# A 30-step recurrence on one Trainium2 chip: its bias inside centred weights in place of a matmul, one power for two groups, and an order in pairs of groups on every engine

## The chip, the cores and the metric

The program runs on all 8 cores of one Trainium2 chip. Each core has its own share of the batch and the cores exchange nothing in the part that changes. The metric is device time in microseconds (us) of the slowest core. The engines of a core are named PE (TensorE, matrix products; PEld is its loading of weights), DVE (VectorE), ACT (ScalarE), POOL (GpSimd) and SP (SyncE). Each engine runs its own instructions in the order in which they were written; between engines, an instruction waits on a semaphore until it has reached a count. The matmuls write into PSUM, which PE, DVE and ACT reach; POOL works on SBUF alone.

## The reference, cut to what matters

Four blocks are added to `x` one after the other. The change touches the second, a step that is applied 30 times to rows of 128 numbers:

```python
def _L0_ffn_ref(x, ln_w, ln_b, W, b):
    def _layernorm(x, w, bias):
        mu = jnp.mean(x, axis=-1, keepdims=True)
        var = jnp.mean(jnp.square(x - mu), axis=-1, keepdims=True)
        return (x - mu) * jax.lax.rsqrt(var + EPS) * w + bias
    def step(h, _):
        h = h + 0.01 * jnp.tanh(h)
        h = h * jax.nn.sigmoid(h)
        h = _layernorm(h, ln_w, ln_b)
        h = jnp.einsum('bsc,dc->bsd', h, W) + b
        return (h, None)
    x, _ = jax.lax.scan(step, x, None, length=30)
    return x
...
x = x + _L0_gnn_ref(_layernorm(x), adj, ...)
x = x + _L0_ffn_ref(_layernorm(x), ...)
x = x + _L1_gnn_ref(_layernorm(x), adj, ...)
x = x + _L1_ffn_ref(_layernorm(x), ...)
```

`x` has 32 x 256 rows of 128, so 1024 rows for each core.

## The kernel before

A core has 16 tiles of 128 rows (partitions) by 128 columns, and its work is in two stages. The first, `stage_conv_recurrence`, does the convolution block for 8 batches of two tiles and then the recurrence; the second, `attentions`, does the last two blocks. A barrier lies between the two.

The recurrence handles groups of two tiles (`TG = 2`), 8 groups in all. One turn of its loop takes one new group into its "front", and in the same turn other groups are at later steps, each engine having one step of some group. The path of a group through one step of the recurrence is:

- DVE and POOL scale the two tiles by one over the deviation: POOL tile 0 (L958), DVE tile 1 (L1054). In the last group of a round ACT has tile 0 instead (L1020). The scale is one number for each row, read through a pointer.
- PE transposes the two tiles (L981) into one of three PSUM banks (`c_xT`, `c_h`, `c_adj`), and ACT copies them to SBUF (`r_hT`, L1025).
- PE computes the product into one of five PSUM banks (`c_dist`, `c_conv`, `c_nmp` and two of `c_gate`): first a bf16 matmul that writes the bias, split into three bf16 rows, into the whole bank (L993), then one fp32 matmul for each tile (L995), which adds to it. The profile shows each fp32 matmul as two instructions.
- ACT takes the tanh (L1011); DVE forms `h = 0.01 t + z` (L1067, the "mix"); ACT applies the silu (L1015); DVE takes the statistics of both tiles in one instruction (L61), then adds the epsilon to the two variances (`r_spread`, L1072), and POOL raises the two to the power -1/2 (`r_scale`, L952).

The mean is not subtracted anywhere: `c["ffn_w"]`, made once in `next_weights` of the first stage, has its columns centred, so that a constant in `h` drops out. `next_weights` also makes the bias row, `b + ln_b @ W`, splits it into three bf16 rows (`split_rows`, five instructions) and has SP move them by three DMAs to three partitions.

The order is fixed by the numbers `TURN, COPY, MULTIPLY, TANH, MIX, SILU, STATS, ROOT = 1, 1, 2, 3, 4, 5, 6, 7`: step K of group m is issued in turn m + K, so that a group's scale of the next round, 8 turns on, comes one turn behind its power. While the first turns run, the last batch of the convolution is finished between them: `FILL, FULL = 6, 9` say before which turns its pieces stand on ACT, DVE and POOL. There is one exception, the last group (`LATE`), whose `x` comes from that last batch. `unread` puts filler matmuls, whose result nobody reads, ahead of the first products, and ten after the last.

Of the kernel before, what the change touches and what calls it, by code (L numbers as in the profile page):

```python
# [215 lines left out]
def gated_conv(nc, ctx, d, c, sem, p):  # L216
# [3 lines left out]
    if True:  # L220
        def sb(n, s, t=F32):
# [76 lines left out]
        def sync(sp):  # L298
# [197 lines left out]
        def vector(dve):  # L496
# [104 lines left out]
            def next_weights():  # L601


                dve.wait_ge(ffn_psum, 1)
                dve.tensor_tensor(ffn_row[:, :], ffn_row[:, :], p_h1[0:1, 0:D], ALU.add).then_inc(ffn_bias_row, 1)
                dve.tensor_scalar(ffn_mid[:, :], p_h1[:, D:2 * D], 1.0 / D, None, ALU.mult).then_inc(ffn_steps, 1)
                dve.wait_ge(ffn_steps, 2)
                dve.tensor_tensor(c["ffn_w"][:, :], ffn_gain[:, :], ffn_mid[:, :], ALU.subtract).then_inc(ffn_steps, 1)
                dve.wait_ge(ffn_bias_row, 1)
                split_rows(dve, ffn_row[:, :], ffn_work[:, :], [ffn_parts[:, n, :] for n in range(3)], ffn_parts_done)  # L610

            def step(n):
# [3 lines left out]
                if n == NEXT_WEIGHTS - 1:  # L616
# [3 lines left out]
                    dve.tensor_scalar(ffn_gain[:, :], ffn_w0, ffn_ln_w, float(D) ** 0.5, ALU.mult, ALU.mult)\  # L620
                       .then_inc(ffn_steps, 1)
# [54 lines left out]
        def tensor(pe):  # L676
# [38 lines left out]
            def bring_in(b, q):  # L715
# [2149 lines left out]
```

## Time and profile before

| | us |
|---|---|
| median of 3 runs | 627.09 (625.77 to 627.35) |
| the profiled execution, whole | 631.44 |
| its span on the slowest core (core 7) | 629.7 |
| spans of the other seven cores | 619.9 to 625.3 |

| engine | busy in the span of 629.7 us | instructions |
|---|---|---|
| PE | 586.8 (93%) | 4604 |
| PEld | 419.8 (67%) | 4604 |
| DVE | 479.5 (76%) | 1558 |
| ACT | 385.9 (61%) | 1027 |
| POOL | 358.8 (57%) | 612 |

A busy time is the sum of what the instructions took, whether or not anything waited for them. The recurrence's own instructions lie between 141 us (the first start value, L1035) and 427 us (the last shift of the next norm). In between, from about 168 to 416 us, the turns repeat with a period of one round, which is 8 turns. Since instructions of one engine overlap a little (the next begins before the last one's recorded end), what an instruction costs its engine is read from start to start, where nothing was waited for.

### The profile page before, as it was taken

How to read it: one execution, taken by the hardware profiler on the slowest of the kernel's cores; microseconds unless marked ns; L12 is line 12 of the kernel's file. 1: busy time of each engine (PE TensorE's matmuls, PEld its weight loads, DVE VectorE, ACT ScalarE, POOL GpSimd, SP SyncE). 2: the span in 40 equal slices, each digit the busy share in tenths (PEclk: the TensorE clock that was granted, in tenths of full speed). 3: DMA queues.
4: the chain of work that ended last, by engine and by line, in shares of the span. 5: the costliest groups of instructions: out<-in, count | busy, mean ns of one | idle time of the engine just before them, and what ended most of it. 6: DMA issues, size and time to landing. Idle time of an engine off the chain costs nothing. (4 is left out here: it accounts for less than half of the span.)

```text
span 629.7 us, 13500 instructions; the slowest of 8 cores (619.9 to 629.7 us)
## 1 busy us (share of the span) xinstructions
PE 586.8 (93%) x4604; PEld 419.8 (67%) x4604; DVE 479.5 (76%) x1558; ACT 385.9 (61%) x1027; POOL 358.8 (57%) x612
## 2 busy tenths in 40 slices
PE   7767999997899999999999999997999999999995
PEld 4656998896677777777777777764665546655663
DVE  6485566669799999999999999994777575573354
ACT  2313444445698988899888898854764386434321
POOL 3174221125699999999999999981596530011242
PEclk9768999998999999999999999998997599999989
DMA  8110001000000000000000000000000000000000
GB/s 210 43 43 20 18 1 34 1 1 1 2 1 2 2 2 1 3 1 1 1 1 2 2 2 1 2 2 0 1 3 1 1 2 3 3 2 1 3 8 25
DMA packets 8859, 7.08 MB, mean 11 GB/s; under 512 B 2649, under 2 KB 8282, under 8 KB 8794
## 3 DMA queue, kind: packets, MB, share of 16 engines
q1 hardware_dynamic: 8466, 6.18, 3.8%
q8 instruction: 38, 0.62, 0.4%
q14 instruction: 27, 0.22, 0.1%
q10 hardware_dynamic: 328, 0.05, 0.0%
HBM read 5.70 MB, written 0.52 MB: 10 GB/s over the span
## 5 line engine op out<-in xcount | busy, mean ns | idle before, releaser
L952 POOL TENSOR_TENSOR r_scale<-r_spread,minus_half 128x2 f32<-128x2 f32 x240 | 169.2, 705 | 30.9 <-DVE r_spread L1072 18.8
L61 DVE BATCH_NORM_STATS2 r_bn<-r_h 128x6 f32<-128x256 f32 x240 | 103.6, 432 | 8.6 <-ACT r_h L1015 2.4
L1015 ACT ACTIVATE r_h<-r_h 128x256 f32<-128x256 f32 x240 | 98.8, 412 | 0.0
L958 POOL TENSOR_SCALAR r_h<-r_h,r_scale 128x128 f32<-128x128 f32 x210 | 79.5, 378 | 0.0
L1054 DVE TENSOR_SCALAR r_h<-r_h,r_scale 128x128 f32<-128x128 f32 x240 | 73.2, 305 | 1.6 <-POOL r_scale L952 1.6
L995 PE MATMUL c_gate<-ffn_w,r_hT 128*128 128x128 f32 x384 | 68.3, 300 | 0.0
L995 PEld LDWEIGHTS c_gate<-ffn_w,r_hT 128*128 128x128 f32 x384 | 50.0, 190 | 11.5
L1072 DVE TENSOR_SCALAR r_spread<-r_bn 128x2 f32<-128x2 f32 x240 | 51.2, 214 | 0.1
L84 POOL TENSOR_TENSOR rstd<-var,minus_half 128x2 f32<-128x2 f32 x24 | 18.3, 764 | 55.0 <-DVE var L78 55.0
L1011 ACT ACTIVATE r_t<-c_gate 128x256 f32<-128x256 f32 x92 | 35.4, 385 | 11.3 <-PE c_gate L995 4.6
L2665 POOL TENSOR_TENSOR t_u_rstd<-t_u_var,minus_half 128x8 f32<-128x8 f32 x4 | 6.6, 1642 | 60.4 <-DVE t_u_var L2383 60.4
L2305 DVE TENSOR_REDUCE t_top<-t_maxima 128x4 f32<-128x1024 f32 (+1 forms) x24 | 29.3, 1222 | 14.9 <-PE t_maxima L1406 14.8
L208 PE MATMUL c_conv<-g_h1u,g_w2u 128*128 128x256 f32 x136 | 40.1, 295 | 0.0
L209 PE MATMUL c_conv<-g_h1r,g_w2u 128*128 128x256 f32 x136 | 39.0, 287 | 0.0
L210 PE MATMUL c_conv<-g_h1u,g_w2r 128*128 128x256 f32 x136 | 38.9, 286 | 0.0
L1067 DVE SCALAR_TENSOR_TENSOR r_h<-r_t,c_gate 128x256 f32<-128x256 f32 x92 | 37.1, 404 | 0.0
L995 PE MATMUL c_conv<-ffn_w,r_hT 128*128 128x128 f32 x192 | 34.2, 300 | 0.0
L995 PE MATMUL c_dist<-ffn_w,r_hT 128*128 128x128 f32 x192 | 34.2, 300 | 0.0
L995 PE MATMUL c_nmp<-ffn_w,r_hT 128*128 128x128 f32 x192 | 34.2, 300 | 0.0
L981 PE MATMUL c_h<-ident,r_h 128*128 128x128 f32 x160 | 31.2, 277 | 1.8 <-POOL r_h L958 1.8
L981 PE MATMUL c_xT<-ident,r_h 128*128 128x128 f32 x160 | 31.4, 278 | 1.1 <-POOL r_h L958 1.1
L981 PE MATMUL c_adj<-ident,r_h 128*128 128x128 f32 x160 | 31.2, 277 | 0.0
(419 smaller groups left out, 1530.8 us busy)
## 6 DMA issues: line engine op xcount, KB each, us to landing
g_adj<-in_adj SPq DMA_DIRECT2D x8, 256.0 KB, 3.6
x<-in_x SPq DMA_DIRECT2D x8, 128.0 KB, 6.4
g_w<-in_conv SPq DMA_DIRECT2D x1, 576.0 KB, 9.6
g_w<-in_conv SPq DMA_DIRECT2D x1, 512.0 KB, 7.0
out<-x SPq DMA_DIRECT2D x4, 128.0 KB, 1.8
g_w<-in_wih SPq DMA_DIRECT2D x1, 384.0 KB, 9.5
w_late<-in_w_late SPq DMA_DIRECT2D x1, 322.0 KB
g_w<-in_w_first SPq DMA_DIRECT2D x1, 256.0 KB, 8.0
```

Source lines behind the costliest of these rows:

```text
L61: return dve.bn_stats(six, two_tiles.rearrange("p t d -> p d t"))
L208: pe.matmul(out, su, mu, start=start, stop=False, skip_group_check=True)
L209: pe.matmul(out, su, mr, start=False, stop=False, skip_group_check=True)
L210: return pe.matmul(out, sr, mu, start=False, stop=stop, skip_group_check=True)
L952: pool.tensor_tensor(scale[:, g, :], spread[:, g, :], c["minus_half"][:, 0:TG], ALU.pow)\
L958: pool.tensor_scalar(h[:, g, a, :], h[:, g, a, :], scale[:, g, a:a + 1], 1.0, ALU.mult, ALU.mult)\
L981: last = pe.transpose(p_hT(m)[:, a, :], h[:, g, a, :], ident[:, :])
L995: last = pe.matmul(bank[:, a, :], hT[:, g, a, :], w[:, :], start=False, stop=True, skip_group_check=True)
L1015: act.activation(h[:, g, :, :], h[:, g, :, :], ACT.Silu).then_inc(silu_done, 1)
L1054: dve.tensor_scalar(h[:, g, a, :], h[:, g, a, :], scale[:, g, a:a + 1], 1.0, ALU.mult, ALU.mult)\
L1067: dve.scalar_tensor_tensor(h[:, g, :, :], t[:, g, :, :], 0.01, source, ALU.mult, ALU.add)\
L1072: dve.tensor_scalar(spread[:, g, :], bn6[:, g, 2::3], D * LN_EPS, None, ALU.add)\
```

## The change

It has three parts.

1. The bias. The copy of the transposed tiles on ACT now adds a constant, `ROW_BIAS = 0.125`, to every element, and `ffn_w` has `(b + ln_b @ W) / (128 * 0.125)` added to each of its 128 rows. The product of the constant row and the weights is then the bias. The bf16 matmul, the split into three rows, and the three DMAs are gone. As the weights' columns no longer sum to zero, the mean has to be subtracted: the scaling instruction is now `(h - mean) * scale`, with both numbers read by pointer, on POOL and DVE alike.
2. The power and the epsilon are taken for a pair of groups at once (128x4 in place of twice 128x2).
3. A turn is a pair of groups: 4 pairs in a round, `LAST + 4` turns. ACT no longer scales; POOL has both tiles of group 1 and tile 0 of all others, DVE tile 1 of all but group 1. `FILL, FULL` are 3 and 4, in turns of pairs.

```diff
@@ recurrence
-    SCALED_BY = [("pool", "dve")] * (GROUPS - 1) + [("act", "dve")]
+    SCALED_BY = [("pool", "dve")] * GROUPS
+    for g in (1,):
+        SCALED_BY[g] = ("pool", "pool")
...
-    TURN, COPY, MULTIPLY, TANH, MIX, SILU, STATS, ROOT = 1, 1, 2, 3, 4, 5, 6, 7
+    FIRST, LAST = PAIRS, (STEPS + 1) * PAIRS
...
-    UNREAD = {9: 8, 10: 4, 11: 3, 12: 4, 13: 4, 14: 4, 15: 3, 16: 2}
+    UNREAD_FIRST = 8
+    UNREAD = {9: 3, 10: 4, 11: 4, 12: 4, 13: 3, 14: 2}
...
+    def scale_group(eng, e, m):
+        g = m % GROUPS
+        for a in range(TG):
+            if SCALED_BY[g][a] == e:
+                k = 2 * (g % 2) + a
+                eng.tensor_scalar(h[:, g, a, :], h[:, g, a, :], bn6[:, g, 3 * a + 1:3 * a + 2],
+                                  scale[:, g // 2, k:k + 1], ALU.subtract, ALU.mult).then_inc(scaled[e], 1)
...
+        def root(q):
+            p = q % PAIRS
+            pool.wait_ge(spread_done, q + 1)
+            pool.tensor_tensor(scale[:, p, :], spread[:, p, :], c["minus_half"][:, 0:2 * TG], ALU.pow)\
+                .then_inc(scale_done, 1)
+
         def turn(n):
...
+            if n == LATE_TURN + 1:
+                root(LATE // 2)
+            if has_front(n):
+                scale_pair(n)
+            if has_back(n - 3) and n != LATE_TURN:
+                root(n - 3)
@@ tensor
+            if has_front(n):
+                turn_over(2 * n)
+            if has_front(n - 1):
+                multiply(2 * (n - 1) + 1)
+            if has_front(n):
+                turn_over(2 * n + 1)
+                multiply(2 * n)
...
-                pe.matmul(bank, c["ones3"][:, :], bias3, start=True, stop=False, skip_group_check=True)
@@ scalar
+        def copy(m):
+            act.wait_ge(turned, fronts(m))
+            act.activation(hT[:, m % GROUPS, :, :], p_hT(m), ACT.Copy, bias=ROW_BIAS).then_inc(copied, 1)
...
+        def first_half(n):
+            if has_front(n - 1):
+                copy(2 * (n - 1) + 1)
+            if has_back(n - 1):
+                tanh(2 * (n - 1))
+            if has_back(n - 2) and 2 * (n - 2) + 1 != LATE:
+                silu(2 * (n - 2) + 1)
+
+        def second_half(n):
+            if has_front(n):
+                copy(2 * n)
...
+            if has_back(n - 1) and 2 * (n - 1) + 1 != LATE:
+                tanh(2 * (n - 1) + 1)
+            if has_back(n - 1):
+                silu(2 * (n - 1))
@@ vector, turn(n), without the branches of the first and last turns
+            if has_back(n - 3) and n != LATE_TURN:
+                stats(2 * (n - 3) + 1)
+            if has_front(n):
+                scale_by(2 * n)
+            if has_back(n - 3) and n != LATE_TURN:
+                spreads(n - 3)
+            if has_back(n - 2) and 2 * (n - 2) + 1 != LATE:
+                mix(2 * (n - 2) + 1)
+            if has_front(n):
+                scale_by(2 * n + 1)
+            if has_back(n - 2):
+                stats(2 * (n - 2))
+            if n < PAIRS:
+                begin(2 * n)
+                if 2 * n + 1 != LATE:
+                    begin(2 * n + 1)
+            if has_back(n - 1):
+                mix(2 * (n - 1))
@@ next_weights (first stage, once)
-                dve.tensor_tensor(ffn_row[:, :], ffn_row[:, :], p_h1[0:1, 0:D], ALU.add).then_inc(ffn_bias_row, 1)
-                dve.tensor_scalar(ffn_mid[:, :], p_h1[:, D:2 * D], 1.0 / D, None, ALU.mult).then_inc(ffn_steps, 1)
-                dve.tensor_tensor(c["ffn_w"][:, :], ffn_gain[:, :], ffn_mid[:, :], ALU.subtract).then_inc(ffn_steps, 1)
-                split_rows(dve, ffn_row[:, :], ffn_work[:, :], [ffn_parts[:, n, :] for n in range(3)], ffn_parts_done)
+                dve.scalar_tensor_tensor(ffn_mid[:, :], p_h1[:, D:2 * D], -1.0 / D, ffn_gain[:, :],
+                                         ALU.mult, ALU.add).then_inc(ffn_steps, 1)
+                dve.scalar_tensor_tensor(c["ffn_w"][:, :], p_h1[:, 0:D], 1.0 / (D * ROW_BIAS), ffn_mid[:, :],
+                                         ALU.mult, ALU.add).then_inc(ffn_steps, 1)
```

In the rows below a row is one instruction with its line, result and inputs, and what it waits for in brackets. First PE in the steady turns, before, from the transposes of one group on:

```order
L981 MATMUL c_h<-ident,r_h 128x128
L993 MATMUL c_gate<-ffn_bias,ones 128x256 [waits g_mixed,g_copied]
L995 MATMUL c_gate<-ffn_w,r_hT 128x128 x2
L981 MATMUL c_adj<-ident,r_h 128x128 [waits g_copied,g_scaled_dve,g_scaled_pool]
L981 MATMUL c_adj<-ident,r_h 128x128
```

and the same engine and place now:

```order
L994 MATMUL c_h<-ident,r_h 128x128 [waits g_copied,g_scaled_dve,g_scaled_pool]
L994 MATMUL c_h<-ident,r_h 128x128
L1008 MATMUL c_dist<-ffn_w,r_hT 128x128 [waits g_mixed,g_copied]
L1008 MATMUL c_dist<-ffn_w,r_hT 128x128
L994 MATMUL c_adj<-ident,r_h 128x128 [waits g_copied,g_scaled_dve,g_scaled_pool]
```

The alternation of transposes of one group and products of the group before it stays; the row of L993 is gone.

Second, DVE in the steady turns, before, two turns (`r_bn` is where the statistics stand):

```order
L61 BN_STATS r_bn<-r_h 128x6 [waits g_silu_done]
L1067 SCALAR_TENSOR_TENSOR r_h<-r_t,c_gate 128x256 [waits g_tanh_done]
L1072 TENSOR_SCALAR r_spread<-r_bn 128x2 [waits g_bn_done]
L1054 TENSOR_SCALAR r_h<-r_h,r_scale 128x128 [waits g_scale_done]
L61 BN_STATS r_bn<-r_h 128x6 [waits g_silu_done]
L1067 SCALAR_TENSOR_TENSOR r_h<-r_t,c_dist 128x256 [waits g_tanh_done]
L1072 TENSOR_SCALAR r_spread<-r_bn 128x2 [waits g_bn_done]
L1054 TENSOR_SCALAR r_h<-r_h,r_scale 128x128 [waits g_scale_done]
```

and one turn of a pair now:

```order
L61 BN_STATS r_bn<-r_h 128x6 [waits g_silu_done]
L950 TENSOR_SCALAR r_h<-r_h,r_bn,r_scale 128x128 [waits g_scale_done]
L1096 TENSOR_SCALAR r_spread<-r_bn 128x4 [waits g_bn_done]
L1104 SCALAR_TENSOR_TENSOR r_h<-r_t,c_gate 128x256 [waits g_tanh_done]
L950 TENSOR_SCALAR r_h<-r_h,r_bn,r_scale 128x128 [waits g_scale_done]
L61 BN_STATS r_bn<-r_h 128x6 [waits g_silu_done]
L1104 SCALAR_TENSOR_TENSOR r_h<-r_t,c_dist 128x256 [waits g_tanh_done]
```

Eight instructions became seven, and six in the pair that holds group 1. POOL, which had power, scale, power, scale, now has scale, scale (three in the pair of group 1), power.

Third, DVE where the first turns are woven into the end of the convolution, before, ahead of `g_pre`, which PE's gate matmuls of the last batch wait for (`r_z` are the start values of the groups, two instructions for each group):

```order
L1035 TENSOR_SCALAR r_z<-x,rstd,shift 128x128 [waits g_next_shift_ready]
L1035 TENSOR_SCALAR r_z<-x,rstd,shift 128x128
L1067 SCALAR_TENSOR_TENSOR r_h<-r_t,r_z 128x256 [waits g_tanh_done]
L580 SCALAR_TENSOR_TENSOR g_pre<-c_conv,g_bn_scale,g_xT 128x256 [waits g_conv_psum]
L200 CAST g_convTu<-g_convT 128x256 [waits g_conv_ready]
```

and now:

```order
L1104 SCALAR_TENSOR_TENSOR r_h<-r_t,r_z 128x256 [waits g_tanh_done] x2
L61 BN_STATS r_bn<-r_h 128x6 [waits g_silu_done]
L1071 TENSOR_SCALAR r_z<-x,rstd,shift 128x128 [waits g_next_shift_ready]
L1071 TENSOR_SCALAR r_z<-x,rstd,shift 128x128
L1071 TENSOR_SCALAR r_z<-x,rstd,shift 128x128 [waits g_next_shift_ready]
L1071 TENSOR_SCALAR r_z<-x,rstd,shift 128x128
L1104 SCALAR_TENSOR_TENSOR r_h<-r_t,r_z 128x256 [waits g_tanh_done]
L90 SCALAR_TENSOR_TENSOR shift<-x_stats,rstd 128x2 [waits g_next_root_ready]
L577 SCALAR_TENSOR_TENSOR g_pre<-c_conv,g_bn_scale,g_xT 128x256 [waits g_conv_psum]
```

Before, the start values of three groups and two mixes stand ahead of `g_pre`; now those of six groups, three mixes and one statistics.

## Rows read from the trace of the kernel before

**Rows 1.** Busy time by stretch: PE, PEld, DVE, ACT, POOL, granted PE clock.
```profile
300.00:320.00 20.00, 20.00 (x132) 14.44 (x130) 19.57 (x73) 17.98 (x58) 18.48 (x35) 1.00 0.00 1
```

**Rows 2.** Groups of instructions from 180 to 400 us: busy us, mean ns, idle before.
```profile
L952 POOL TENSOR_TENSOR r_scale<-r_spread,minus_half 128x2 f32<-128x2 f32 x200 | 140.7, 704 | 17.5 <-DVE r_spread L1072 6.8
...
L1054 DVE TENSOR_SCALAR r_h<-r_h,r_scale 128x128 f32<-128x128 f32 x201 | 61.4, 305 | 0.0
...
L1072 DVE TENSOR_SCALAR r_spread<-r_bn 128x2 f32<-128x2 f32 x201 | 42.7, 213 | 0.0
...
L1020 ACT ACTIVATE r_h<-r_h,r_scale 128x128 f32<-128x128 f32 x25 | 9.8, 393 | 0.0
```

**Rows 3.** Waits from 180 to 400 us: us in total, times, longest.
```profile
PEld c_gate L993 <- ACT r_hT L1025: 10.6, 63, 0.2
```

**Rows 4.** Timeline, one loop over ACT and PE: start us, us.
```profile
299.90 0.38 ACT L1025 ACTIVATE r_hT<-c_adj 128x256 f32<-128x256 f32 x1
...
300.50 0.28 PE L993 MATMUL c_gate<-ffn_bias,ones 3*128 3x256 bf16 x1
...
300.71 0.71 PE L995 MATMUL c_gate<-ffn_w,r_hT 128*128 128x128 f32 x4
...
301.45 0.39 ACT L1011 ACTIVATE r_t<-c_gate 128x256 f32<-128x256 f32 x1
...
301.74 0.41 ACT L1015 ACTIVATE r_h<-r_h 128x256 f32<-128x256 f32 x1
...
302.04 0.38 ACT L1025 ACTIVATE r_hT<-c_h 128x256 f32<-128x256 f32 x1
```

**Rows 5.** Timeline of DVE where it waits for nothing.
```profile
164.43 0.15 DVE L1072 TENSOR_SCALAR r_spread<-r_bn 128x2 f32<-128x2 f32 x1
164.50 0.28 DVE L1054 TENSOR_SCALAR r_h<-r_h,r_scale 128x128 f32<-128x128 f32 x1
164.70 0.42 DVE L61 BATCH_NORM_STATS2 r_bn<-r_h 128x6 f32<-128x256 f32 x1
165.04 0.40 DVE L1067 SCALAR_TENSOR_TENSOR r_h<-r_t,c_gate 128x256 f32<-128x256 f32 x1
165.36 0.15 DVE L1072 TENSOR_SCALAR r_spread<-r_bn 128x2 f32<-128x2 f32 x1
```

**Rows 6.** Timeline of DVE, start values with two pointers.
```profile
142.81 0.59 DVE L1035 TENSOR_SCALAR r_z<-x,rstd,shift 128x128 f32<-128x128 f32 x2
143.32 0.41 DVE L1067 SCALAR_TENSOR_TENSOR r_h<-r_t,r_z 128x256 f32<-128x256 f32 x1
```

**Rows 7.** Timeline, scalings of POOL and DVE at one time.
```profile
303.93 0.39 POOL L958 TENSOR_SCALAR r_h<-r_h,r_scale 128x128 f32<-128x128 f32 x1
303.99 0.40 DVE L1054 TENSOR_SCALAR r_h<-r_h,r_scale 128x128 f32<-128x128 f32 x1
```

**Rows 8.** Timeline of POOL: two turns, and a power 128x8.
```profile
301.71 0.39 POOL L958 TENSOR_SCALAR r_h<-r_h,r_scale 128x128 f32<-128x128 f32 x1
302.07 0.70 POOL L952 TENSOR_TENSOR r_scale<-r_spread,minus_half 128x2 f32<-128x2 f32 x1
302.76 0.37 POOL L958 TENSOR_SCALAR r_h<-r_h,r_scale 128x128 f32<-128x128 f32 x1
...
561.26 1.64 POOL L2665 TENSOR_TENSOR t_u_rstd<-t_u_var,minus_half 128x8 f32<-128x8 f32 x1 [38.62 <-DVE t_u_var L2383]
```

**Rows 9.** Timeline of PE: gap ahead of the gates, first steady group, and DVE's last shift.
```profile
145.52 0.44 PE L208 MATMUL c_gate<-g_w3u,g_convTu 128*128 128x384 f32 x1 [2.81 <-DVE g_convTr L202]
...
168.26 0.38 PE L981 MATMUL c_xT<-ident,r_h 128*128 128x128 f32 x2
...
426.97 0.16 DVE L90 SCALAR_TENSOR_TENSOR shift<-x_stats,rstd 128x2 f32<-128x2 f32 x1 [0.50 <-POOL rstd L84]
```

**Rows 10.** Busy time by stretch, as in rows 1.
```profile
146.00:149.00 3.00, 3.00 (x12) 3.00 (x11) 3.00 (x13) 1.45 (x4) 1.01 (x2) 0.55 0.00 0
...
161.00:164.00 3.00, 1.87 (x11) 1.15 (x10) 1.78 (x7) 2.10 (x7) 1.29 (x3) 1.00 0.00 0
```

More of the change, by code:

```diff
@@ L933, in places, with has_front, has_back, ends @@
+    TURNS = LAST + 4
+    LATE = GROUPS - 1
+    LATE_TURN = 6
+    UNREAD_FIRST = 8
+    UNREAD = {9: 3, 10: 4, 11: 4, 12: 4, 13: 3, 14: 2}
+    UNREAD_END = 10
+    def has_front(q):
+        return FIRST <= q < LAST
+    def has_back(q):
+        return 0 <= q < LAST - PAIRS
+    def ends(q):
+        return LAST - PAIRS <= q < LAST
+    def in_order(late_behind):
+        order = [m for m in range((LAST - PAIRS) * 2) if m != LATE]
+        order.insert(order.index(late_behind) + 1, LATE)
         return {m: k + 1 for k, m in enumerate(order)}
-    tanh_place, mix_place, silu_place, stats_place = (places(k) for k in (TANH, MIX, SILU, STATS))
@@ new lines, in fronts, with shares @@
+    def fronts(m):
+        return m - GROUPS + 1
+    def shares(e, m):
+        return sum(SCALED_BY[k % GROUPS].count(e) for k in range(GROUPS, m + 1))
+    def scale_group(eng, e, m):
[5 more added lines that the diff above has]
+                                  scale[:, g // 2, k:k + 1], ALU.subtract, ALU.mult).then_inc(scaled[e], 1)
@@ new lines, in turn_over @@
+        def turn_over(m):
+            g = m % GROUPS
+            if fronts(m) == 1:
+                product_free(pe, 0)
+                unread(pe, product_banks[0], UNREAD_FIRST)
+            for e in scaled:
+                pe.wait_ge(scaled[e], shares(e, m))
+            if fronts(m) > TURNED_BANKS:
+                pe.wait_ge(copied, fronts(m) - TURNED_BANKS)
+            else:
+                turned_free(pe, fronts(m) - 1)
+            for a in range(TG):
+                last = pe.transpose(p_hT(m)[:, a, :], h[:, g, a, :], ident[:, :])
+            last.then_inc(turned, 1)
@@ new lines, in multiply @@
+        def multiply(m):
+            g = m % GROUPS
+            pe.wait_ge(copied, fronts(m))
+            if fronts(m) > PRODUCT_BANKS:
+                pe.wait_ge(mixed, mix_place[m - PRODUCT_BANKS])
+            else:
+                product_free(pe, fronts(m) - 1)
+            bank = p_z(m)
+            unread(pe, product_banks[(m - GROUPS) % PRODUCT_BANKS], UNREAD.get(m, 0))
+            for a in range(TG):
+                last = pe.matmul(bank[:, a, :], hT[:, g, a, :], w[:, :], start=True, stop=True,
+                                 skip_group_check=True)
+            last.then_inc(product, 1)
@@ L1027, in scalar, with tanh @@
-        return turn
+        def copy(m):
+            act.wait_ge(turned, fronts(m))
+            act.activation(hT[:, m % GROUPS, :, :], p_hT(m), ACT.Copy, bias=ROW_BIAS).then_inc(copied, 1)
+        def tanh(m):
+            g = m % GROUPS
+            if m < GROUPS:
+                act.wait_ge(z0_ready, m + 1)
+                source = z0[:, g, :, :]
+            else:
+                act.wait_ge(product, fronts(m))
+                source = p_z(m)
+            act.activation(t[:, g, :, :], source, ACT.Tanh).then_inc(tanh_done, 1)
@@ L1132, in _ @@
                     passed(LAST_B)
+                if n == FULL + 1:
+                    candidate(LAST_B)
+                first_half(n)
                 if n == FULL:
                     gates(LAST_B)
[L1135 to L1137 removed]
+                second_half(n)
         @block.vector
```

223 lines of the change are left out of this document (79 added, 144 removed).

## The prediction

> **What bounds the kernel now.** I began with the busy time by stretch. In the steady turns [rows 1] PE is busy 20.00 of 20 us, DVE 19.57, POOL 18.48, ACT 17.98, at a granted clock of 1.00: four engines look nearly full, so shares settle nothing, and what ends each wait must be read. The groups from 180 to 400 us give the period: 200 powers, and ACT's scaling, which comes once a round, 25 times in 220 us [rows 2]. A round is 220 / 25 = 8.80 us, so two groups take 2.20 us.
>
> The waits say that PE, though "busy", stands 0.17 us (10.6 / 63) for ACT's copy ahead of the bias matmul in most turns [rows 3]. The timeline closes this to a loop [rows 4]: ACT's copy starts at 299.90, the bias matmul 0.60 later at 300.50, the products 0.21 later, tanh 0.74 after that, silu 0.29, and the copy of the group two turns on 0.30 later at 302.04. That is 2.14 us for two groups, or 8.56 a round; the missing 0.24 fall where ACT has the scaling as a fourth instruction.
>
> The other engines lie close behind. DVE without waits goes from start to start in 0.07 (epsilon), 0.20 (scale), 0.34 (statistics), 0.32 (mix) [rows 5], 0.93 a group, and it is lengthened by POOL: where both scale at once DVE's takes 0.40, not 0.28 [rows 7]. The means of 213 and 305 ns [rows 2] against 0.15 and 0.28 [rows 5] put this at 0.09 a group, or, with 7 scalings of POOL in 8 groups, at 0.10 for each. POOL needs 0.69 for a power and 0.36 for a scaling [rows 8]: for two groups 2 x 0.69 + 1.75 x 0.36 = 2.01. PE's own need is at most 1.07 - 0.17 = 0.90 a group.
>
> **The change, part by part, for a pair of groups.** What counts is the new period P against 2.20.
>
> *Loop over ACT and PE.* ACT keeps the cycle copy, tanh, silu for each group, and PE its alternation. The loop loses the 0.21 of the bias matmul: 2.14 - 0.21 = 1.93. The added constant in the copy is an immediate of an instruction that is there already; I take nothing for it, with ends of -0.02 and +0.03 us (the spread of the activations' durations in rows 4). ACT's scaling goes, and with it the 0.24 a round. ACT alone needs 2 x (0.29 + 0.30 + 0.31) = 1.80.
>
> *PE.* 2 x (0.90 - 0.21) = 1.38, some 70% of the period; no bound.
>
> *DVE.* Statistics and mix stay: 2 x 0.66 = 1.32. One epsilon for two: 0.07 (four numbers in place of two are hidden in the fixed part). Scalings: 7 in a round of 8 groups, that is 1.75 a pair. They now read mean and scale by pointers. Such instructions are in the trace as start values: two of them take 0.51 from start to start [rows 6], 0.255 each, so 1.75 x 0.255 = 0.45. Sum 1.84. Then POOL's collisions: 2.25 scalings of POOL a pair (9 in a round of 8 groups). At 0.10 each if all meet a DVE scaling, 0.23; but the first of each pair runs beside DVE's statistics, which show no such lengthening, so I take 0.12, with ends 0 and 0.23. DVE: 1.96 (1.84 to 2.07).
>
> The Trainium skill, "VectorE: DVE Perf Modes", section "What auto-detection actually checks", says that an instruction with one source takes the mode with both ports when source and result lie in SBUF, and names no exception for pointers. Rows 5 and 6 differ by 0.055 all the same, so the measurement decides; by the rule DVE would need 0.10 less and the loop of 1.93 would bound P. The page "GPSIMD Engine Reference", section "Specifications", says that POOL shares its SBUF interfaces with VectorE and that the two contend in such modes. That speaks against giving POOL more scalings; rows 7 agree, and 0.12 stands in my sum for it.
>
> *POOL.* The power of 128x4 is not in the trace. 128x2 takes 0.69 and 128x8 takes 1.64 [rows 8]; on a straight line 128x4 takes 0.69 + 2 x 0.158 = 1.01. The ends are the two rows themselves. A scaling with two pointers isn't there either: 0.36 is the low end, 0.46 the high one, if POOL pays DVE's ratio of 0.255 / 0.20. POOL: 1.01 + 2.25 x 0.36 = 1.82 (up to 2.05). The pair of group 1 needs 1.01 + 3 x 0.36 = 2.09, more than P, but the next ones 1.73, and the power has room: it ends some 0.4 us before DVE's first scaling of the next turn.
>
> *Do the pairs fit together?* Put the turn's first statistics at 0. DVE's first scaling starts at 0.34, the epsilon at 0.6, the power runs from about 0.85 to 1.86, DVE needs it at P + 0.34 = 2.3. The last mix of the turn starts at 1.7 and ends at 2.1; its silu follows, the next copy 0.31 later, product and tanh as in the loop, and the next silu could start 0.06 before the next last mix is done. So DVE and the loop are within 0.1 of each other, and engines so near each other rarely reach the higher of them exactly. I take P = 1.98.
>
> *Steady turns.* The first steady front in the trace is group 17 at 168.26 [rows 9]; 230 groups, 115 pairs, follow. 115 x (2.20 - 1.98) = 25.3 us saved. With P = 1.93 it is 31, with P = 2.10 it is 11.5.
>
> *First turns.* Ahead of `g_pre` DVE now has three more groups of start values (3 x 0.51), one mix (0.32) and one statistics (0.34): 2.2 us. PE's gap before the gates of the last batch, 2.81 us today [rows 9], grows to some 5, and the last batch arrives that much later. But between 149 and 163 us DVE no longer has these pieces, and the chain from the gates over candidate, update, norm and start values to the fronts of groups 14 and 15 has waits of over 2 us in it: PE has 1.87 busy of 3.00 us at 161 to 164 [rows 10]. I follow it to nearly the same time as now and set 0, from -2 to +3.
>
> *Last turns and next_weights.* In the last turns DVE has less, and the end still runs through power and shift [rows 9]. The weights are made once, inside batches in which DVE and SP have slack; nine small DVE instructions become four, two matmuls come to PE and three DMAs go. Together 0, from -1 to +1.
>
> **Sum.** -25.3 + 0 + 0. The profiled execution took 631.44 us (span 629.7) and would take 606.1; the median of the runs lies 4.35 below it, so 627.09 - 25.3 = 602 us.
>
> **Rivals.**
> *POOL becomes the bound.* For it: a pair of 2.01 today is the nearest to 2.20 of all needs, and neither of its new instructions has a row. Against it: one power fewer. With the dear scaling and some waiting P = 2.08 to 2.12, saving about 12: 615 us.
> *The gain is eaten at both ends of the recurrence.* The first turns wait for the last batch, and the 2.2 us on DVE are not made up; with the clock lowered longer ahead of the gates (0.55 at 146 to 149 us after the gap [rows 10]) it is 5 us: 607.
> *Slower: the power of four costs like that of eight.* If a power's time goes in steps and 128x4 takes 1.64, POOL needs 1.64 + 0.81 = 2.45 a pair, and since its powers and scalings alternate on one engine nothing hides it: 115 x 0.25 = +29, 656 us. It decides from a power of 2.20 - 0.81 = 1.39 us on. For it only that the trace has no row between.
> *The clock falls.* PE goes from about 85% of real work to 70%. At 161 to 164 us it was granted 1.00 with 1.87 of 3.00 busy; 0.55 came only behind the gap of 2.81 us [rows 9, 10]. If it ran at the lower level (1.2 in place of 2.4 GHz), PE's 1.38 would become up to 2.8 and its part of the loop 0.6 longer: P about 2.8, +69, 696 us. The Trainium skill, "TensorE: Matmul & The Clock Gate", section "What's actually happening", says that activity releases the throttle and idleness brings it back; the trace agrees behind the gap, and no row shows it for waits as short as these.
> *The pairs don't fit* and a wait that I overlooked keeps P at 2.20: 627 us.
>
> **How the numbers follow.** Forecast (P 1.92 to 2.05) 0.68; POOL 0.14; both ends 0.07; other waits that leave no change 0.03; the power 0.04; the clock 0.02; other losses 0.02. The forecast's own range is 592 to 612; the POOL rival stretches it to 618, and about 0.15 is left outside. A measurement of this kernel can tell 0.3%, 1.9 us, from no change: faster 0.89, same 0.03, slower 0.08.
>
> **What would show it.** Per round, four powers of 128x4 in about 7.9 us, each near 1.0 us; DVE scalings near 0.33 recorded and start to start 0.26; no L993 and the copy-to-copy distance of two groups 1.93 to 2.0; PE waiting 0.2 to 0.3 us before its transposes for DVE's scaling; the granted clock 1.00 from 170 us on; fronts of group 17 at 167 to 171 us. I am wrong if POOL has no idle time before its powers, if the period is set by PE waiting for POOL's scaling, or if the clock falls.

## The result, and the profile after

The changed kernel takes 715.99 us (median of 4 runs, 715.06 to 717.34) against 627.04 us before (625.77 to 627.35): 1.1425 times as long, 95% interval 1.14 to 1.1449. The forecast was 602 us in a range of 592 to 618, and the only slower rivals were priced at 656 and 696. It was wrong in sign and by 114 us. Some executions of every kernel fall into a slower state, in which cores show a lower granted clock; of the times below, 641.59 in run 3 and 650.47 in run 2 are such, and no ratio counts them.

Each ratio of an experiment below is taken against executions of the kernel before made alongside it, whose medians lay between 628 and 630 us, so it can differ a little from its time over 627.04.

The costliest groups of the changed kernel, whole execution (busy us, mean ns, idle before and what ended it); they answer to [rows 2]:

```profile
L950 POOL TENSOR_SCALAR r_h<-r_h,r_bn,r_scale 128x128 f32<-128x128 f32 x270 | 220.3, 823 | 12.2
L950 DVE TENSOR_SCALAR r_h<-r_h,r_bn,r_scale 128x128 f32<-128x128 f32 x210 | 73.0, 347 | 111.1 <-POOL r_scale L962 111.1
L962 POOL TENSOR_TENSOR r_scale<-r_spread,minus_half 128x4 f32<-128x4 f32 x120 | 123.1, 1026 | 10.8 <-DVE r_spread L1096 10.8
```

The first row stands out: the same scaling, on a tile of the same size, takes 823 ns on POOL and 347 on DVE; before, POOL took 0.37 to 0.39 us for its form [rows 8]. The power of four, 1.03, costs what the straight line said. DVE now stands 111 us in front of its scaling, waiting for that power. In the stretches (columns as in [rows 1]) POOL alone is full:

```profile
300.00:320.00 20.00, 15.39 (x84) 13.43 (x84) 13.01 (x45) 13.59 (x40) 19.27 (x24) 0.74 0.00 1
...
440.00:460.00 20.00, 11.23 (x81) 9.31 (x82) 13.51 (x47) 13.99 (x41) 19.34 (x23) 1.00 0.00 1
```

The timeline of the changed kernel shows the cycle:

```profile
301.62 1.03 POOL L962 TENSOR_TENSOR r_scale<-r_spread,minus_half 128x4 f32<-128x4 f32 x1
...
302.68 0.34 DVE L950 TENSOR_SCALAR r_h<-r_h,r_bn,r_scale 128x128 f32<-128x128 f32 x1 [1.77 <-POOL r_scale L962]
302.75 1.64 POOL L950 TENSOR_SCALAR r_h<-r_h,r_bn,r_scale 128x128 f32<-128x128 f32 x2
...
303.67 0.69 PE L994 MATMUL c_adj<-ident,r_h 128*128 128x128 f32 x2 [0.83 <-POOL r_h L950]
304.36 1.03 POOL L962 TENSOR_TENSOR r_scale<-r_spread,minus_half 128x4 f32<-128x4 f32 x1
```

POOL: power 1.03, 0.10 until its first scaling, which waits for the semaphore of that power (301.62 + 1.03 to 302.75), two scalings 1.64, and at once the next power: 2.74 from power to power, and 0.8 more in the pair that has three scalings. The mean pair, from the first to the last power in the row below, is (398.2 - 180.8) / 74 = 2.94 us, against 2.20:

```profile
L962 POOL TENSOR_TENSOR r_scale<-r_spread,minus_half x75: 1022/1025/1029, 180.8 to 398.2; 128x4 f32<-128x4 f32 x75
```

115 pairs x 0.74 = 85 us. The timeline of core 7 agrees: the front of group 17 comes at 171.05 (168.26 before [rows 9]) and the last shift at 513.46 (426.97 [rows 9]), so 2.8 us are lost in the first turns and 83.7 from there to the end of the recurrence. Nearly all of the loss is a longer pair, and the longer pair is POOL's: from 180 to 400 us it had no idle time ahead of its powers, and PE waited up to 1.1 us for its scalings.

### The profile page after: what moved, and what is told of

Its sections match the earlier page's. It is cut to its first block and busy times, and to the rows that moved or that the text cites. A ratio compares the mean times of both kernels' runs of the same rounds, so it can differ in the third digit from the quotient of the medians.

```text
span 714.1 us, 12804 instructions; the slowest of 8 cores (708.9 to 714.1 us)
## 1 busy us (share of the span) xinstructions
PE 550.7 (77%) x4366; PEld 428.1 (60%) x4366; DVE 457.2 (64%) x1403; ACT 396.9 (56%) x997; POOL 454.3 (64%) x552
## 5 line engine op out<-in xcount | busy, mean ns | idle before, releaser
L950 POOL TENSOR_SCALAR r_h<-r_h,r_bn,r_scale 128x128 f32<-128x128 f32 x270 | 220.3, 823 | 12.2
L950 DVE TENSOR_SCALAR r_h<-r_h,r_bn,r_scale 128x128 f32<-128x128 f32 x210 | 73.0, 347 | 111.1 <-POOL r_scale L962 111.1
L962 POOL TENSOR_TENSOR r_scale<-r_spread,minus_half 128x4 f32<-128x4 f32 x120 | 123.1, 1026 | 10.8 <-DVE r_spread L1096 10.8
L1008 PEld LDWEIGHTS c_gate<-ffn_w,r_hT 128*128 128x128 f32 x384 | 60.3, 223 | 0.7 <-ACT r_hT L1026 0.4
L994 PEld LDWEIGHTS c_h<-ident,r_h 128*128 128x128 f32 x160 | 18.8, 155 | 53.3 <-POOL r_h L950 51.8
L994 PEld LDWEIGHTS c_adj<-ident,r_h 128*128 128x128 f32 x160 | 19.3, 159 | 51.7 <-POOL r_h L950 50.2
L994 PEld LDWEIGHTS c_xT<-ident,r_h 128*128 128x128 f32 x160 | 18.5, 154 | 51.0 <-POOL r_h L950 49.2
L1026 ACT ACTIVATE r_hT<-c_adj 128x256 f32<-128x256 f32 x80 | 30.5, 381 | 17.0 <-PE c_adj L994 16.7
L1026 ACT ACTIVATE r_hT<-c_xT 128x256 f32<-128x256 f32 x80 | 30.5, 381 | 16.0 <-PE c_xT L994 15.7
L1026 ACT ACTIVATE r_hT<-c_h 128x256 f32<-128x256 f32 x80 | 30.5, 381 | 16.0 <-PE c_h L994 15.9
```

The lines of the kernel that those rows point to most:

```text
L950: eng.tensor_scalar(h[:, g, a, :], h[:, g, a, :], bn6[:, g, 3 * a + 1:3 * a + 2], scale[:, g // 2, k:k + 1], ALU.subtract, ALU.mult).then_ ...
L962: pool.tensor_tensor(scale[:, p, :], spread[:, p, :], c["minus_half"][:, 0:2 * TG], ALU.pow)\
L994: last = pe.transpose(p_hT(m)[:, a, :], h[:, g, a, :], ident[:, :])
L1008: last = pe.matmul(bank[:, a, :], hT[:, g, a, :], w[:, :], start=True, stop=True, skip_group_check=True)
L1026: act.activation(hT[:, m % GROUPS, :, :], p_hT(m), ACT.Copy, bias=ROW_BIAS).then_inc(copied, 1)
```

## The experiments

Two explanations of 0.82 us were open at first: the second pointer, or something else in the instruction. Below, the period of a pair is read for each kernel as above, from its first to its last power between 180 and 400 us (two powers to a pair where the order is the old one).

**1. One pointer on POOL.**

```
-  eng.tensor_scalar(h, h, bn6 mean, scale, ALU.subtract, ALU.mult)
+  mean = 0.0 if e == "pool" else bn6 mean
+  eng.tensor_scalar(h, h, mean, scale, ALU.subtract, ALU.mult)
```

> The changed kernel, with one edit: on POOL the scaling subtracts the immediate 0.0 in place of the mean read by pointer, so POOL's tiles keep their mean (that part of the computation is left out); DVE's keep both pointers. Theory (the second pointer makes POOL's scaling dear): its 823 ns fall back to the 0.36 to 0.38 us that the scaling with one pointer took before, POOL needs 1.03 + 0.1 + 2.25 x 0.36 = 1.94 us for a pair, and the loop over ACT and PE (1.93) or DVE (1.96) sets the period: about 2.0 us a pair, some 604 us in all, near what I had predicted. Rival 1 (two real arithmetic steps, a subtract and a multiply, make it dear, whatever the operands): it stays at 0.82 and the time at 716. Rival 2 (the order in pairs costs by itself, POOL only hid it): POOL's scaling falls, but the period stays above 2.2 us and the time above 627.

Measured: 698.68 us (697.21 to 700.43), ratio 1.1141 (1.111 to 1.1172), pair 2.79 us. Groups of POOL, 180 to 400 us:

```profile
L951 POOL TENSOR_SCALAR r_h<-r_h,r_scale 128x128 f32<-128x128 f32 x178 | 134.1, 762 | 8.0
L963 POOL TENSOR_TENSOR r_scale<-r_spread,minus_half 128x4 f32<-128x4 f32 x79 | 81.1, 1026 | 0.0
```

With one pointer a scaling still takes 762 ns. The pointer is worth 0.06 us; some 0.4 us belong to what is left, and what is left is "subtract, then multiply" in place of "multiply, then multiply".

**2. The kernel before, with a second pointer on POOL** (`scale` and a column of ones, multiply and multiply).

> The kernel before, with one edit: POOL's scaling multiplies by the scale and then by a one read through a second pointer, in place of the immediate 1.0; the result is the same. Theory (second pointer): 371 ns become about 0.82 us, POOL needs 2 x 0.70 + 1.75 x 0.80 = 2.80 us for two groups in place of 2.20, 115 x 0.6 = 69 us more, about 696 us. Rival 1 (the subtract, or the statistics' tile as a source of the pointer): it stays at 0.37 and the time at 627.

Measured: 635.39 us (the other execution took 650.47), one execution, too few to price the whole closely, with a pair of 2.25; it is far from the 696 of a second pointer that costs 0.45. And for the instruction, 180 to 400 us:

```profile
L958 POOL TENSOR_SCALAR r_h<-r_h,r_scale,ones 128x128 f32<-128x128 f32 x171 | 81.0, 474 | 0.0
```

A second pointer costs POOL 0.10 us here: the high end of the prediction, 0.46, was about right for what it priced.

**3. The pairs' order and the power of four alone.** The bias is a matmul again, the weights are centred, the scaling is `(h * scale) * 1`.

```
-  (h - mean) * scale;  copy + ROW_BIAS;  products with start=True
+  (h * scale) * 1;     copy;             bias matmul, then products with start=False
```

> The order in pairs and the power for two groups alone: the recurrence of the changed kernel with the bias matmul back in its old place ahead of the products, centred weights, one pointer on POOL and DVE, no constant in the copy. Theory: POOL needs 1.94 us a pair, DVE 1.39 + 1.75 x 0.20 and collisions, about 1.9, and the loop over ACT and PE has the bias matmul's 0.21 again: 2.14 us a pair, against 2.20 before; 115 x 0.06 = 7 us less, 620 us. Rival (pairs cost by themselves): slower than 627.

Measured: 623.14 us (621.52 to 641.59), ratio 0.9929 (0.9904 to 0.9954), pair 2.14. POOL has idle time again (180 to 400 us):

```profile
L966 POOL TENSOR_TENSOR r_scale<-r_spread,minus_half 128x4 f32<-128x4 f32 x103 | 104.8, 1018 | 22.3 <-DVE r_spread L1101 22.3
L954 POOL TENSOR_SCALAR r_h<-r_h,r_scale 128x128 f32<-128x128 f32 x231 | 83.9, 378 | 10.2
```

So the order in pairs does no harm by itself. What it gains, 0.06 a pair, is the 0.24 of a round that ACT's scaling cost the kernel before: four pairs of 2.14 are 8.56, against 8.80, and this kernel, like the changed one, has no scaling on ACT.

**4. As 3, with the bias matmul issued ahead of PE's wait for the copy.**

```
+  pe.matmul(bank, ones3, bias3, start=True, stop=False)
   pe.wait_ge(copied, fronts(m))
-  pe.matmul(bank, ones3, bias3, start=True, stop=False)
```

> The same as the one before, with one edit: the bias matmul is issued ahead of PE's wait for ACT's copy, into the 0.17 us in which PE stands, and only the products wait. Theory (the loop copy, bias, products, tanh, silu sets the period): the 0.21 leaves the loop, which is 1.93 us, and DVE and POOL at 1.9 to 1.95 are next: about 1.98 us a pair, 602 us. Rival (PE's own work is the bound, or the wait of PE for the copy was only a symptom): no change against the kernel with the bias matmul in its old place, about 620.

Measured: 621.73 us (620.99 to 621.88), ratio 0.9914 (0.9894 to 0.9933), pair 2.14 as in 3. The waits of run 4 (180 to 400 us):

```profile
PEld c_gate L1010 <- issue: 13.8, 82, 0.2
```

and its timeline:

```profile
300.75 0.38 PE L998 MATMUL c_h<-ident,r_h 128*128 128x128 f32 x2
301.06 0.09 PEld L1010 LDWEIGHTS c_gate<-ffn_bias,ones 3*128 3x128 bf16 x1 [0.17 <-issue]
301.06 0.28 PE L1010 MATMUL c_gate<-ffn_bias,ones 3*128 3x256 bf16 x1
301.27 0.52 PEld L1013 LDWEIGHTS c_gate<-ffn_w,r_hT 128*128 128x128 f32 x4
301.27 0.71 PE L1013 MATMUL c_gate<-ffn_w,r_hT 128*128 128x128 f32 x4
...
301.82 0.38 PE L998 MATMUL c_adj<-ident,r_h 128*128 128x128 f32 x2
```

The gap of 0.17 us stands there as before, though the wait for ACT's copy is now behind it. It is not a wait for the copy, as I had read [rows 3]; the kernel before has the same gap 17 times with no wait named (180 to 400 us):

```profile
PEld c_gate L993 <- issue: 2.8, 17, 0.2
```

PE goes from transposes to bias in 0.31, to the products in 0.21, to the next transposes in 0.55: 1.07 a group, with nothing to wait for. Twice that is the 2.14 of [rows 4].

**5. The same on the kernel before.**

> The kernel before, with the bias matmul issued ahead of TensorE's wait for ScalarE's copy instead of behind it. If TensorE waited 0.17 us for the copy in each group, as the prediction on record read it, the bias matmul now fills that wait and a group turns in about 1.0, some 605 to 615 us. By the theory formed since (the 0.17 is dead time of TensorE ahead of a bf16 weight load behind fp32 work, and its own turn sets the pace), nothing is won: 624 to 628.

Measured: 629.96 us (627.86 to 635.29), ratio 1.0016 (0.9978 to 1.0055), pair 2.20. No gain, and the gap stays under its other name (180 to 400 us):

```profile
PEld c_gate L992 <- issue: 13.4, 80, 0.2
```

In the kernel before, too, the 0.17 was no wait for the copy.

**6. The kernel before without the bias matmul** (the bias is left out of the result).

> The kernel before without the matmul that brings the recurrence's bias; the bias is left out of the result. Theory (TensorE's own turn sets the 1.10 us of a group in the kernel before: transposes to bias 0.31, bias 0.21, products to transposes 0.54): the turn falls by 0.3 or more, and the next limit is last, GpSimd with 0.69 + 0.37 + the wait for its own power, or ScalarE with 0.37 + 0.38 + 0.42 less their overlap, at 1.03 to 1.07 a group; 627 - 230*0.05 = 615 us, range 605 to 620. Rival (the loop through ScalarE and VectorE sets it, and TensorE only waits in it): the matmul lay beside ScalarE's copy, and the time stays at 625 to 628.

Measured: 617.74 us (616.76 to 621.89), ratio 0.9805 (0.9744 to 0.9865), pair 2.09. The timeline now shows PE waiting, which it did not do before:

```profile
300.16 0.44 PE L981 MATMUL c_h<-ident,r_h 128*128 128x128 f32 x2
...
301.32 0.20 PEld L981 LDWEIGHTS c_adj<-ident,r_h 128*128 128x128 f32 x2 [0.46 <-POOL r_h L958]
```

POOL is full (180 to 400 us):

```profile
L952 POOL TENSOR_TENSOR r_scale<-r_spread,minus_half 128x2 f32<-128x2 f32 x211 | 147.9, 701 | 5.9 <-DVE r_spread L1071 5.9
L958 POOL TENSOR_SCALAR r_h<-r_h,r_scale 128x128 f32<-128x128 f32 x183 | 73.7, 403 | 0.0
```

PE's own turn set the pace before, but for the 0.24 of a round with ACT's scaling; without the bias matmul POOL sets it, with a pair 5% shorter.

**7. Seven forms of the scaling on POOL,** one for each group of the kernel before.

```
+  g 0: (h * scale) * 1.0     L960      g 1: (h * scale) + 0.0    L962
+  g 2: (h * scale) + mean    L964      g 3: (h - 0.0) * scale    L966
+  g 4: (h - mean) * scale    L968      g 5: (h + 0.0) * scale    L970
+  g 6: (h * 1.0) * scale     L972
```

> The kernel before, with GpSimd's scaling of tile 0 written in seven forms, one for each of the groups 0 to 6, so that one trace prices each: (h*scale)*1, the form of before; (h*scale)+0; (h*scale)+mean, the mean by a pointer; (h-0)*scale; (h-mean)*scale, the form of after; (h+0)*scale; (h*1)*scale. Where a row's mean is added or left in, the centred weights take it out again, so the values stay the same. Theory (the pair of operations sets the price on GpSimd, and subtract then multiply is the dear pair): the first form stays at 0.37 us, (h-0)*scale and (h-mean)*scale cost 0.76 and 0.82, as in the changed kernel and in its run with one pointer; the rest tells whether the price hangs on subtraction, on any addition, or on the multiplication with the scale standing second. If it is the subtraction alone, (h+0)*scale and (h*scale)+0 cost 0.37; if it is any pair that is not two multiplications, they cost 0.76 too. Rival (0.82 is no property of the form but of the changed kernel's surroundings, VectorE's two-pointer scalings or matmuls beside it): all seven forms lie between 0.36 and 0.50 here. The whole kernel: with four or five of seven forms dear, GpSimd's four groups take at most 0.82 + 0.69 = 1.51 us each against a turn of 2.20 of two... a turn of 1.10 a group, so the dear groups exceed it by up to 0.2 to 0.4 and the time rises to 640 to 700 us by the theory, and stays at 627 to 640 by the rival.

Measured (one execution, 652.3 us), groups of POOL from 180 to 420 us:

```profile
L968 POOL TENSOR_SCALAR r_h<-r_h,r_bn,r_scale 128x128 f32<-128x128 f32 x25 | 20.8, 833 | 0.1
L966 POOL TENSOR_SCALAR r_h<-r_h,r_scale 128x128 f32<-128x128 f32 x26 | 19.7, 758 | 0.0
L964 POOL TENSOR_SCALAR r_h<-r_h,r_scale,r_bn 128x128 f32<-128x128 f32 x26 | 11.5, 442 | 0.0
L972 POOL TENSOR_SCALAR r_h<-r_h,r_scale 128x128 f32<-128x128 f32 x25 | 10.1, 402 | 0.0
L960 POOL TENSOR_SCALAR r_h<-r_h,r_scale 128x128 f32<-128x128 f32 x25 | 9.3, 371 | 0.0
L962 POOL TENSOR_SCALAR r_h<-r_h,r_scale 128x128 f32<-128x128 f32 x25 | 9.2, 367 | 0.0
L970 POOL TENSOR_SCALAR r_h<-r_h,r_scale 128x128 f32<-128x128 f32 x25 | 9.1, 365 | 0.0
```

One execution, seven prices: every form with a subtraction takes 758 or 833 ns, every form without one 365 to 442. `(h + 0) * scale` at 365 beside `(h - 0) * scale` at 758 shows it at its barest. The rival (0.82 comes from what stands beside it in the changed kernel) is out: here VectorE scales as in the kernel before. The forms stand at different groups of a round; that this does not make the difference is borne out by whole kernels, runs 1, 9 and 10.

**8. Is it any subtraction?** Six forms, on POOL and DVE alike.

> The kernel before, with the scaling written in six forms by group, on GpSimd (tile 0) and on VectorE (tile 1) alike: (h*scale)-0; (h*scale)-mean; (h+mean)*scale; (h-mean)*scale; h*scale alone; the rest (h*scale)*1. The centred weights take out a row's mean, so the values stay. Theory 1 (on GpSimd any subtraction is dear, wherever it stands): 0.76 and 0.82 us for the first two forms, 0.44 to 0.48 for (h+mean)*scale, 0.82 for (h-mean)*scale, 0.37 or less for h*scale alone. Theory 2 (only subtraction in the first place is dear): the first two at 0.37 and 0.44. On VectorE no form is dear: by the changed kernel 0.26 from start to start with a second pointer, against 0.20 for (h*scale)*1, the same for subtraction and addition; a rival there is that subtraction, not the pointer, makes the 0.06, and then (h+mean)*scale takes 0.20.

Measured (one execution, 663.12 us), 180 to 420 us:

```profile
L966 POOL TENSOR_SCALAR r_h<-r_h,r_bn,r_scale 128x128 f32<-128x128 f32 x25 | 23.2, 930 | 0.0
L962 POOL TENSOR_SCALAR r_h<-r_h,r_scale,r_bn 128x128 f32<-128x128 f32 x24 | 18.9, 789 | 0.0
L960 POOL TENSOR_SCALAR r_h<-r_h,r_scale 128x128 f32<-128x128 f32 x24 | 18.7, 777 | 0.0
...
L968 POOL TENSOR_SCALAR r_h<-r_h,r_scale 128x128 f32<-128x128 f32 x24 | 14.5, 605 | 0.0
...
L964 POOL TENSOR_SCALAR r_h<-r_h,r_bn,r_scale 128x128 f32<-128x128 f32 x25 | 11.0, 440 | 0.1
```

`(h * scale) - 0` (L960) and `(h * scale) - mean` (L962) are as dear as subtraction in front, and `(h + mean) * scale` (L964) takes 440: it is the subtraction, wherever it stands. Unexpected is L968, `h * scale` with no second operation: 605 ns, dearer than with a useless `* 1` (378 in this run). DVE's forms were changed with POOL's, so how much of 605, or of the 930 of `(h - mean) * scale` (833 in run 7), comes from the neighbour stays open. For the same reason this run doesn't settle what subtraction costs DVE: recorded means were 280 for `(h * scale) - 0`, 334 for `(h * scale) - mean`, 454 for `(h + mean) * scale` and 484 for `(h - mean) * scale`, so there at most a small part is the subtraction's.

**9. The changed kernel with `(h * scale) * 1` on POOL,** DVE as changed (on POOL's tiles the mean is left in).

> The changed kernel, with GpSimd's tiles scaled as in the kernel before, (h*scale)*1, and VectorE's as changed, (h-mean)*scale; the mean is thus not taken out of GpSimd's tiles (nine of a round's sixteen), and these tiles' values differ. Order, power of four and the bias in the weights stay. Theory (the whole loss is the price of subtract then multiply on GpSimd): a scaling falls from 0.82 to 0.37, GpSimd's pair to 1.03 + 0.10 + 2.25*0.37 = 1.96 us, and the pair turns in 1.96 to 2.05, VectorE or GpSimd last, so the kernel takes 627 + 2.8 - 115*(2.20 - 2.0) = 607 us, range 600 to 614, close to the prediction on record. Rival 1 (the order in pairs itself is a chain that does not close below 2.13, as in the runs with the bias matmul in the pair's order): 620 to 624. Rival 2 (GpSimd is slowed by what stands beside it, VectorE's scalings with two pointers): a scaling stays over 0.6 and the kernel over 670.

Measured: 601.55 us (600.56 to 605.3), ratio 0.9582 (0.9533 to 0.9631). Its powers:

```profile
L966 POOL TENSOR_TENSOR r_scale<-r_spread,minus_half x110: 1012/1014/1024, 180.3 to 393.3; 128x4 f32<-128x4 f32 x110
```

a stretch (columns as in [rows 1]):

```profile
300.00:320.00 20.00, 18.37 (x125) 14.17 (x124) 19.61 (x70) 19.36 (x64) 19.02 (x34) 1.00 0.00 1
```

and its longest waits, 180 to 390 us (us in total, times, longest):

```profile
PEld c_adj L998 <- POOL r_h L951: 12.2, 36, 0.5
...
DVE r_h L954 <- POOL r_scale L966: 5.2, 26, 0.2
```

The pair is (393.3 - 180.3) / 109 = 1.954 us. DVE, ACT and POOL are all nearly full, and what the others wait for is POOL. This one instruction form, on one engine, is the whole difference between 716 and 602; the form has both the subtraction and the second pointer in it, and run 10 parts them.

**10 and 11. The changed kernel whole, without subtraction on POOL.** DVE writes `minus_mean` in one more instruction of 128x4, and POOL computes `(h + minus_mean) * scale`; the output is the reference's. First with POOL's nine tiles of a round's sixteen, then with eight (tile 0 of every group).

```
+  dve.tensor_scalar(minus_mean[:, p, :], bn6 means, -1.0, None, ALU.mult).then_inc(spread_done, 1)
-  eng.tensor_scalar(h, h, bn6 mean, scale, ALU.subtract, ALU.mult)
+  pool.tensor_scalar(h, h, minus_mean, scale, ALU.add, ALU.mult)
   run 11 only:
-  for g in (1,):
-      SCALED_BY[g] = ("pool", "pool")
```

> The changed kernel whole, with GpSimd's scaling written as (h + minus_mean)*scale; a new VectorE step of 128x4, ahead of the one that adds the epsilon, writes minus_mean. The output is the reference's. Theory (on GpSimd subtraction is what costs): a scaling takes 0.37 to 0.46 us, by the priced forms (h+0)*scale 0.365 and two pointers 0.44; with 9 of a round's 16 tiles GpSimd's pair is 1.02 + 0.10 + 2.25*0.45 = 2.13 us, VectorE's is 1.97 + 0.08 = 2.05, so the pair turns in about 2.13 and the kernel takes 601.6 + 115*0.13 = 617 us, range 608 to 622. Rival (an addition of a pointer ahead of a multiplication costs as subtraction does, only additions of a constant are cheap): 0.82 a scaling, and about 716 us.

> As the run with minus_mean, and GpSimd scales one tile of each group (8 of a round's 16 tiles, as before), VectorE the other. Theory: GpSimd's pair falls to 1.02 + 0.10 + 2*0.45 = 2.02 us, VectorE's rises to 1.97 + 0.08 + 0.25*0.26 = 2.11, which is then the later of the two: 601.6 + 115*0.13 = 616 us, range 606 to 622. Rival (VectorE is not last, its small step hides in a wait): the pair follows GpSimd's 2.02, and the kernel takes 606 us.

Measured, nine tiles: 625.97 us (625.26 to 626.87), ratio 0.9918 (0.9889 to 0.9946), pair 2.175. Eight tiles: 604.33 us (603.89 to 604.58), ratio 0.9578 (0.9521 to 0.9635), pair 1.984. Nine tiles, 200 to 400 us:

```profile
L951 POOL TENSOR_SCALAR r_h<-r_h,r_minus_mean,r_scale 128x128 f32<-128x128 f32 x207 | 97.1, 477 | 9.6
L966 POOL TENSOR_TENSOR r_scale<-r_spread,minus_half 128x4 f32<-128x4 f32 x92 | 96.2, 1045 | 0.0
```

Eight tiles, a stretch (columns as in [rows 1]):

```profile
280.00:300.00 20.00, 18.69 (x122) 14.33 (x123) 20.00 (x82) 19.02 (x62) 18.96 (x32) 1.00 0.01 2
```

Run 10 keeps both pointers and the order and takes away only the subtraction (DVE has an instruction more): from 716 to 626 us. With nine tiles POOL is the bound, and it was priced too low: (96.2 + 97.1 + 9.6) / 92 = 2.21 in recorded times, where I had 2.13, and 626 where I had 617. With eight, POOL's 1.00 + 0.10 + 2 x 0.45 = 2.00 and a DVE that is busy all 20 us meet. I expected 616 there, with DVE at 2.11, and it takes 604 with DVE at 1.98. The 2.11 was built on run 9's pair as if DVE had set it; by DVE's own prices, 2 x 0.66 [rows 5], twice 0.07 for the small instructions and 2 x 0.255 [rows 6], it is 1.97, with nothing for collisions. This kernel beats the one before by 4.2%, its median lies 16% below the changed one's, and it computes all of the result.

## Why the prediction was wrong, point by point

- **The step that failed: POOL's scaling.** "A scaling with two pointers isn't there either: 0.36 is the low end, 0.46 the high one." The search for a nearest row looked at the number of pointers, which DVE's start values [rows 6] had too, but those multiply and add. That the operations themselves change from multiply, multiply to subtract, multiply was read in the diff and given no price. Measured: 0.82. With 1.03 + 0.10 + 2.25 x 0.82 = 2.98 (2.94 measured) in place of 1.82, POOL's pair is 0.74 above the old period, and 115 x 0.74 = 85 us is nearly all of the loss of 89. Against the forecast period of 1.98 it is 0.96 too long, and 115 x 0.96 = 110 us is nearly all of the miss of 114. The mechanism was among the rivals, "slower: the power of four costs like that of eight", with its right consequence (POOL alternates powers and scalings, so nothing hides what is added) and the wrong instruction. All three signs that I had named for being wrong came: no idle time before POOL's powers, PE waiting for POOL's scaling, and a clock that falls, though this last cost nothing (below).
- **The loop over ACT and PE** was a misreading. [Rows 3] name ACT's copy as what ended 0.17 us of idle time; runs 4 and 5 show that the gap stays when there is nothing to wait for. PE was the bound, with a turn of 1.07 of its own; "PE's own need is at most 1.07 - 0.17" was too low. That the loop added up to 2.14 was no evidence: in steady turns the distance from any instruction to the same one two groups later is the period, whatever sets it. What the matmul took is seen in the changed kernel where PE waits for nothing between two groups (timeline of core 7):

```profile
280.84 0.44 PE L994 MATMUL c_xT<-ident,r_h 128*128 128x128 f32 x2 [0.40 <-POOL r_h L950]
281.12 0.61 PE L1008 MATMUL c_gate<-ffn_w,r_hT 128*128 128x128 f32 x4
281.62 0.44 PE L994 MATMUL c_h<-ident,r_h 128*128 128x128 f32 x2
```

  From transposes to transposes it is 0.78, so the matmul cost 0.29, not 0.21, and PE needs 1.56 a pair, not 1.38. The added constant in the copy cost nothing: 381 ns recorded, 0.38 us before [rows 4]. The direction came out right all the same (run 6: -1.95%).
- **DVE's sum**: 1.84 without collisions was about right, and the 0.12 for collisions was too much: in run 11 DVE is full at 1.98 with an instruction of 0.07 more, 0.25 of a scaling more and, by its prices, none. Two-pointer scalings go from start to start in 0.26 in the changed kernel, as taken from [rows 6].
- **The power of 128x4**: 1.01 forecast, 1.03 measured. Right. The rival that it costs what 128x8 costs is out.
- **P = 1.98 with cheap scalings**: 1.954 in run 9. But POOL, not DVE, is last there: PE's transposes wait up to 0.5 us for POOL's scaling. POOL's sum of 1.82 lacked the 0.10 between its power and the scaling behind it. 627.09 - 115 x 0.246 = 598.8 beside 601.55 measured; the agreement with the forecast of 602 owes something to luck.
- **First turns**: 0, from -2 to +3. Measured +2.8, inside the range. In run 9, on its core 7, the front of group 17 comes at 166.76, 1.5 earlier than before, so most of the 2.8 was POOL's too. On core 7 PE's gap ahead of the gates is 5.19 us, as forecast ("some 5").
- **The clock.** I had said that no row shows it falling for waits as short as these. In the changed kernel it falls in some stretches: at 300 to 320 us its mean was 0.74, a mixture of the two levels, and at 440 to 460 us it was 1.00, with PE waiting up to 1.1 us for POOL in both. In run 1 PE waits longer still, and the clock stays at 1.00 (a stretch, and PE's longest waits from 180 to 500 us):

```profile
300.00:320.00 20.00, 11.70 (x84) 9.73 (x84) 14.48 (x49) 14.98 (x44) 19.29 (x24) 1.00 0.01 2
...
PE c_h L995 <- POOL r_h L951: 43.1, 47, 1.5
```

  So the length of these waits alone doesn't tell the level, and what decides between the stretches stays open. It cost nothing: seven powers of the changed kernel span 17.2 us from 301.6 and 17.2 us from 442.4, and POOL is equally full (19.27 and 19.34 of 20 us) at 0.74 and at 1.00. Run 1, at 1.00, is at 699 us all the same, so the rival of the clock does not explain the loss. The Trainium skill, "TensorE: Matmul & The Clock Gate", section "What's actually happening", has activity releasing the throttle and idleness bringing it back; the trace agrees in so far as the clock stayed at 1.00 from 180 to 400 us in run 9, where PE is busy 18 of 20 us, and fell in the changed kernel; run 1, as idle as that one and at 1.00, is not explained by it.
- **The chances.** 0.08 on slower was too little for a sum in which the engine with two of its instructions in no row carried a margin of 0.38 in 2.20. The high end was made by a ratio borrowed from DVE. The Trainium skill, "GPSIMD Engine Reference", section "3.1 Elementwise — side-by-side cycle accounting", shows this engine going through the elements in a software loop, while VectorE is a pure datapath. Run 7 agrees with a price set by software (365 and 758 ns by operation alone); that the loop for a subtraction is another one is inferred, and no run looked inside. By that page no ratio of DVE bounds POOL's price from above.

## What to carry to other kernels

An instruction is priced by engine and by its operations, not by shape and pointers alone: a new pair of operations on POOL is a new instruction, and until a row shows it, its bound is wide. On POOL add a negated operand rather than subtract, if another engine can negate it cheaply. And before a wait in the profile becomes a loop, ask whether the gap has the same length every time: 0.17 us at each of the 63 turns of [rows 3] is a fixed cost, not a race between two engines.

## What the runs showed of the hardware that I had not expected

- POOL, 128x128 fp32 in SBUF: two multiplications, or multiplication and addition, 365 to 402 ns; with a subtraction in either place 758 to 777; a second pointer 0.06 to 0.10 more (0.01 in run 8 with the subtraction second); up to 0.10 more or less with what runs beside it (833 and 930 for one form in runs 7 and 8); multiplication alone 605 in its one reading.
- PE stands 0.17 us ahead of a bf16 weight load that follows fp32 transposes, with no wait named for it (run 4). Where the products follow the transposes directly they start 0.28 us after them (281.12 after 280.84 in the changed kernel), against 0.31 for the bias alone.
- POOL stands 0.10 us between a power and an instruction of its own that waits for it, in the changed kernel (302.65 to 302.75 in the timeline above).
